# State-space, feed-forward and QKV stages in one program, with QKV's weights and first chunk prepared during the last feed-forward chunk

## The edit

The state-space, feed-forward and QKV stages no longer open blocks of their own. Each returns one function per engine, and one block runs the three in a row, so that only semaphores order them:

```diff
-                with ExitStack() as stage:
-                    s5_stage(nc, scope(stage), sem, psum, a, ident, columns, s5, x, w1_stage, y_first, vec_dram, y_dram)
-            with ExitStack() as stage:
-                ffn_stage(nc, scope(stage), sem, psum, a, ident, columns, w1_stage, y_first, vec_dram, y_dram, z_dram)
-        nc.clear_and_free_semaphores(used)
-        nc.all_engine_barrier()
...
-                qkv_stage(nc, scope(stage), sem, psum, a, ident, columns, raw_weight, first, z_dram, q_dram, k_dram, v_dram)
+            with nc.Block() as block:
...
+                @block.tensor
+                def _(pe):
+                    for stage in (one, two, three):
+                        stage["tensor"](pe)
...
+        nc.clear_and_free_semaphores(used)
+        nc.all_engine_barrier()
```

The state-space stage now runs layer norm, transposes and split for a ninth chunk, the first of the feed-forward stage, and splits the first piece of W1. Its copy of the first y chunk is read back earlier:

```diff
+            if c == B + 1:
+                sp.dma_start(y_first[:, :, :], rows(y_dram, 0)).then_inc(y_first_ld, 16)
...
+            if c == STEPS - 2:
+                act.wait_ge(norm_ready, TT * STEPS)
+                act.wait_ge(w1_ld, 32)
+                act.activation(ahead["w1_hi"][:, :, :], w1_stage[0][:, :, :], ACT.Copy).then_inc(whi_ready, 1)
```

In the feed-forward stage GpSimd splits six of the eight weight pieces instead of five, ScalarE and VectorE one, after the state-space stage has ended on them:

```diff
-    LO_DVE = [(1, 0), (1, 1), (2, 0)]
-    POOL = [(1, 3), (2, 1), (1, 2), (2, 2), (2, 3)]
+    HI_ACT = [(1, 0), (2, 0)]
+    LO_DVE = [(1, 0), (2, 0)]
+    POOL = [(1, 1), (1, 2), (2, 1), (2, 2), (1, 3), (2, 3)]
...
+        state_space["finished"](pool)
+        pool.wait_ge(wlo_dve, 1 + FP)
```

The last feed-forward chunk (16 tiles j) also turns QKV's weight in twelve pieces of four transposes, through the two PSUM banks TR and TR + 1, sorts and turns the biases at j = 14, and ends with the layer norm, transposes and split of QKV's first chunk (i = NCH). ScalarE takes the high part of each piece, VectorE the low one:

```diff
+    UNITS = {4: (0,), 5: (1,), 6: (2,), 7: (3,), 9: (4, 5), 10: (6, 7), 12: (8, 9), 13: (10, 11)}
...
+        def turn_weight(n):
+            part, k = divmod(n, KT)
+            if k == 0:
+                pe.wait_ge(later["w_ld"][part], 16)
+            if n < 2:
+                pe.wait_ge(u_ready, KT * B * NCH + 2)
+            else:
+                pe.wait_ge(later["wlo_ready"], n - 1)
+            for m in range(KT):
+                mm = pe.transpose(psum[:, TR + n % 2, m * P:(m + 1) * P], later["raw"][part][:, m, k * P:(k + 1) * P], ident[:, :])
+            mm.then_inc(later["wt_tp"], 1)
...
+        def back(i, b, following, last=False):
+            c = 2 * i + b
+            for j in range(FT):
+                up(c, j)
+                if last:
+                    for n in UNITS.get(j, ()):
+                        turn_weight(n)
+                    if j == BIAS_AT:
+                        turn_biases()
+                if j == FT - 1 and following:
+                    following((0, 1))
+                if j >= 1:
+                    down(c, j - 1, following if j == FT - 1 else None)
+            down(c, FT - 1)
```

More of the change, by code:

```diff
@@ L419, in s5_stage, with chunk_in @@
     TR, BU, CY = 0, 2, 6
+    def chunk_in(c):
+        return x[c % B] if c < STEPS else y_first
     def rows(dram, c):
@@ L424, in rows @@
         return dram.rearrange("b l d -> (b l) d")[at:at + CH].rearrange("(t p) d -> p t d", p=P)
[L426 to L478, removed]
-                for k in range(KT):
[L480 to L537, removed]
-                    act.activation(u[k % 2][:, :], psum[:, TR + k % 2, :], ACT.Identity, scale=gain[:, k:k + 1], bias=shift[:, k:k + 1]).then_inc(u_ready, 1)
-                    if k == 0 and c >= NU:
-                        act.wait_ge(cy_ready, TT * (c - NU + 1))
-                    act.activation(u_hi[c % NU][:, k, :], psum[:, TR + k % 2, :], ACT.Identity, scale=gain[:, k:k + 1], bias=shift[:, k:k + 1]).then_inc(u_ready, 1)
-            def split_state(c):
-                for n in range(2):
-                    act.wait_ge(state_ready, 2 * c + n + 1)
-                    if n == 0 and c >= B:
-                        act.wait_ge(cy_ready, TT * (c - 1))
-                    act.activation(s_hi[c % B][:, n, :], state[c % B][:, n, :], ACT.Copy).then_inc(shi_ready, 1)
-            take_root(0)
-            normalise(0)
-            take_root(1)
-            modulate(0)
@@ new lines, in tensor, with turn, project_in, project_out @@
+    def tensor(pe):
+        def turn(c, ks):
+            pe.wait_ge(norm_ready, TT * (c + 1))
+            for k in ks:
+                if KT * c + k >= 2:
+                    pe.wait_ge(u_ready, 2 * (KT * c + k - 1))
+                for t in range(TT):
+                    mm = pe.transpose(psum[:, TR + k % 2, t * P:(t + 1) * P], norm[:, t, k * P:(k + 1) * P], ident[:, :])
+                mm.then_inc(tr_ready, 1)
+        def project_in(c):
+            if c >= B:
+                pe.wait_ge(back_ready, 4 * (c - 1))
+            for k in range(KT):
+                pe.wait_ge(ulo_ready, KT * c + k + 1)
+                for n in range(2):
+                    mm = split_matmuls(nc, psum[:, BU + 2 * (c % B) + n, :], s5["b_hi"][:, k, n * P:(n + 1) * P],
+                                       s5["b_lo"][:, k, n * P:(n + 1) * P], u_hi[c % NU][:, k, :], u_lo[c % NU][:, k, :], k == 0, k == KT - 1)
+            mm.then_inc(bu_ready, 1)
+        def project_out(c, ts):
+            b = c % B
+            for t in ts:
+                if t == 0 and c == 0:
+                    pe.wait_ge(clo_ready, 2 * B)
+                    pe.wait_ge(dlo_ready, KT * B)
+                if TT * c + t >= 2:
+                    pe.wait_ge(y_ready, TT * c + t - 1)
+                tok = slice(t * P, (t + 1) * P)
+                out = psum[:, CY + t % 2, :]
+                for n in range(2):
+                    if t == 0:
+                        pe.wait_ge(slo_ready, 2 * c + n + 1)
+                    split_matmuls(nc, out, s_hi[b][:, n, tok], s_lo[b][:, n, tok], c_hi[b][:, n, :], c_lo[b][:, n, :], n == 0, False)
+                for k in range(KT):
+                    mm = split_matmuls(nc, out[:, k * P:(k + 1) * P], u_hi[c % NU][:, k, tok], u_lo[c % NU][:, k, tok],
+                                       d_hi[b][:, k, :], d_lo[b][:, k, :], False, k == KT - 1)
+                mm.then_inc(cy_ready, 1)
+        turn(0, range(KT))
+        for c in range(STEPS):
+            project_in(c)
+            turn(c + 1, (0, 1))
+            if c > 0:
+                project_out(c - 1, (0,))
+            turn(c + 1, (2, 3))
+            if c > 0:
+                project_out(c - 1, range(1, TT))
+        project_out(STEPS - 1, range(TT))
@@ new lines, in ffn_stage @@
+def ffn_stage(nc, sb, sem, psum, a, ident, columns, state_space, ahead, w1_middle, later, stage, y_first, vec_dram, y_dram, z_dram):
+    NP = 4
+    FP = FT // NP
+    w2_hi, w2_lo = [], []
+    for p in range(NP - B):
+        w2_hi.append(sb(f"w2_hi{p}", [P, FP, D], F32R))
+        w2_lo.append(sb(f"w2_lo{p}", [P, FP, D], F32R))
+    w2_hi = w2_hi + ahead["w2_hi"]
+    w2_lo = w2_lo + [sb(f"w2_lo{p}", [P, FP, D], F32R) for p in range(NP - B, NP)]
+    w1_hi, w1_lo = ([ahead[f"w1_{n}"]] + w1_middle[n] + [sb(f"w1_{n}{NP - 1}", [P, KT, FP * P], F32R)] for n in ("hi", "lo"))
@@ L701, in ffn_stage @@
     y = [y_first, stage[1]]
-    norm = sb("ffn_norm", [P, TT, D])
-    gate = [sb(f"ffn_gate{b}", [P, D]) for b in range(B)]
+    norm = ahead["norm"]
+    gate = ahead["gate"]
     stats = sb("ffn_stats", [P, TT, 6])
@@ new lines, in scalar, with split_high, front, split @@
+    def scalar(act):
+        state_space["finished"](act)
+        act.sem_inc(u_ready, KT + 2)
+        act.sem_inc(root_ready, 1)
+        act.sem_inc(g_ready, 2)
+        act.sem_inc(glo_ready, G_FREE)
+        act.sem_inc(down_ready, DOWN_FREE)
+        act.sem_inc(acc_ready, ACC_FREE)
+        def split_high(w, p):
+            wait_loaded(act, w, p)
+            for f in range(FP):
+                act.activation(w2_hi[p][:, f, :], raw(w, p)[:, f, :], ACT.Copy).then_inc(whi_ready, 1)
+        def front(i, b):
+            c = 2 * i + b
+            act.wait_ge(stat, MOMENT_STEPS * (c + 1))
+            act.activation(root[:, :], var[:, :], ACT.Sqrt).then_inc(root_ready, 1)
+        def split(i, b):
+            c = 2 * i + b
+            for k in range(KT):
+                act.wait_ge(tr_ready, KT * c + k + 1)
+                act.wait_ge(ulo_ready, KT * c + k + 1)
+                gain, shift = (V_GAIN_1, V_SHIFT_1) if isinstance(i, int) and i == NCH else (V_GAIN_F, V_SHIFT_F)
+                act.activation(u[k % 2][:, :], psum[:, TR + k % 2, :], ACT.Identity, scale=columns[:, gain, k, b:b + 1],
+                               bias=columns[:, shift, k, b:b + 1]).then_inc(u_ready, 1)
+        def gelu(c, j):
+            act.wait_ge(h_ready, FT * c + j + 1)
+            act.wait_ge(glo_ready, FT * c + j - 1 + G_FREE)
+            act.activation(g[j % 2], psum[:, H + j % 2, :], ACT.Gelu_apprx_tanh, bias=b1_col[:, j:j + 1]).then_inc(g_ready, 1)
+            act.wait_ge(g_ready, FT * c + j + 3)
+            if j == 1:
+                act.wait_ge(acc_ready, TT * c + ACC_FREE)
+            else:
+                act.wait_ge(down_ready, (FT - 1) * c + max(j - NH + 1, 0) + DOWN_FREE)
+            act.activation(h_hi[j % NH][:, :], g[j % 2], ACT.Copy).then_inc(ghi_ready, 1)
+        split_high(*HI_ACT[1])
```

(217 more changed lines are left out.)

1140 lines of the change are left out of this document (515 added, 625 removed).

## The computation

```python
y_mod = _ln(y) * (1 + scale_a[:, None]) + shift_a[:, None]
y = y + gate_a[:, None] * _s5(y_mod, ...)            # complex diagonal recurrence over the tokens
y_mod = (_ln(y) * (1 + scale_c[:, None]) + shift_c[:, None]) * (1 + scale_ff[:, None]) + shift_ff[:, None]
h = jax.nn.gelu(y_mod @ W1 + b1)                     # 512 -> 2048
z = y + gate_ff[:, None] * (h @ W2 + b2)             # 2048 -> 512
...
h = _sln(z, w, ln_g, ln_b, Wg, bg, Wb, bb)           # layer norm, then gamma * ln + beta
qkv = (h @ Wqkv.T + bqkv).reshape(B, N, num_heads, hd, 3)
att = jax.nn.softmax(jnp.einsum('bhqd,bhkd->bhqk', q, k), axis=-1) / D ** 0.5
out = jnp.einsum('bhqk,bhkd->bhqd', att, v) @ Wp.T + bp
h1 = out + z
return _sln(h1, w, ...) + h1
```

## The kernel as it stood

| | |
|---|---|
| time, median of 3 runs | 3102.53 us (3099.68 to 3111.16) |
| profiled execution, its own time | 3103.81 us |
| its span | 3102.0 us |
| mean granted TensorE clock over the span | 0.977 |
| PE (TensorE matmul) busy | 2956.4 us, 95% |
| DVE (VectorE) busy | 2013.7 us, 65% |
| POOL (GpSimd) busy | 1741.9 us, 56% |
| ACT (ScalarE) busy | 1509.9 us, 49% |

### Its profile

How to read it: one execution, slowest core, us unless ns; L and a number is a source line. 1 busy time by engine, 2 the same in 40 slices (tenths; PEclk the granted TensorE clock), 3 DMA queues, 4 the chain that set the end, 5 groups by cost and what they waited for, 6 DMA issues and landing times. The chain is left out here.

```text
span 3102.0 us, 41235 instructions
## 1 busy us (share of the span) xinstructions
PE 2956.4 (95%) x15050; PEld 1937.7 (62%) x15050; DVE 2013.7 (65%) x3567; ACT 1509.9 (49%) x2743; POOL 1741.9 (56%) x742
## 2 busy tenths in 40 slices
PE   4897999999999799999999999999999999999987
PEld 2786878878887687765555555555555555555456
DVE  7864332222221555778888888888888888888448
ACT  3532233232332222146666666666666666666634
POOL 2763210111110211138888888888889888888834
PEclk7998999999999899999999999999999999999989
DMA  5433100000000446375668866687765877666557
GB/s 220 154 136 122 41 22 7 28 28 27 28 14 4 166 181 216 132 186 118 133 129 186 185 133 136 130 185 158 153 137 128 172 163 163 135 132 129 109 198 276
DMA packets 148124, 395.73 MB, mean 128 GB/s; under 512 B 11430, under 2 KB 29354, under 8 KB 127448
## 3 DMA queue, kind: packets, MB, share of 16 engines
q0 software_dynamic: 22608, 164.64, 26.5%
q1 hardware_dynamic: 125322, 228.50, 23.7%
HBM read 144.25 MB, written 83.92 MB: 74 GB/s over the span
## 5 line engine op out<-in xcount | busy, mean ns | idle before, releaser
L1679 ACT ACTIVATE probs<-psum 128x512 f32<-128x512 f32 x2048 | 1053.2, 612 | 551.2 <-PE psum L1597 548.5
L1705 DVE TENSOR_REDUCE part_max<-psum 128x1 f32<-128x512 f32 x1984 | 1219.0, 681 | 123.0 <-PE psum L1582 120.4
L1812 POOL TENSOR_TENSOR pair<-probs 128x2048 f32<-128x2048 f32 x255 | 1194.2, 4714 | 150.5 <-ACT probs L1679 144.9
L1597 PE MATMUL psum<-queries,keys 97*128 97x512 f32 x2048 | 849.7, 417 | 5.2 <-ACT probs L1679 2.8
L1582 PE MATMUL psum<-keys,queries 96*128 96x512 f32 x1984 | 802.5, 405 | 2.8
L1597 PEld LDWEIGHTS psum<-queries,keys 97*128 97x128 f32 x2048 | 386.5, 189 | 341.2 <-issue 210.9
L1609 PE MATMUL psum<-probs,values 128*32 128x512 f32 x4096 | 494.0, 600 | 0.0
L1582 PEld LDWEIGHTS psum<-keys,queries 96*128 96x128 f32 x1984 | 376.8, 190 | 125.5 <-DVE part_max L1705 48.4
L983 DVE TENSOR_TENSOR h_lo<-w_stage,h_hi 128x512 fp32r<-128x512 f32 x128 | 99.5, 777 | 515.8 <-ACT h_hi L918 515.8
L911 ACT ACTIVATE w_stage<-psum,b_col 128x512 f32<-128x512 f32 x128 | 88.1, 689 | 498.2 <-PE psum L38 498.2
L1609 PEld LDWEIGHTS psum<-probs,values 128*32 128x32 f32 x4096 | 107.0, 109 | 234.4 <-ACT probs L1679 136.1
(11 more groups left out here) (312 smaller groups left out, 3733.6 us busy)
## 6 DMA issues: line engine op xcount, KB each, us to landing
pair<-pair POOLq DMA_DIRECT2D x157, 1024.0 KB, 7.3
queries<-q_parts SPq DMA_DIRECT2D x96, 256.0 KB, 5.2
keys<-k_parts SPq DMA_DIRECT2D x42, 512.0 KB, 8.9
x<-in_x_dram SPq DMA_DIRECT2D x8, 1024.0 KB, 7.8
y<-in_x_dram SPq DMA_DIRECT2D x8, 1024.0 KB, 6.1
y_rows<-y SPq DMA_DIRECT2D x8, 1024.0 KB, 4.4
qkv_z<-z_rows SPq DMA_DIRECT2D x8, 1024.0 KB, 5.6
q_parts<-qk_hi SPq DMA_DIRECT2D x32, 256.0 KB, 2.0
```

The source lines that it names most:

```text
L1597: nc.tensor.matmul(psum[:, SC + unit % 3, :], keys[place(count)[0]][0:R + 1, h, kt * P:(kt + 1) * P], queries[count % NQ][0:R + 1, h, :], ...
L1679: act.activation(probs[tile % NPROB][:, h, :], psum[:, SC + unit % 3, :], ACT.Exp).then_inc(exp_ready, 1)
L1705: dve.tensor_reduce(part_max[:, h * TT + qt, kc:kc + 1], max_slot(), AX.X, ALU.max).then_inc(max_read, 1)
L1812: pool.tensor_tensor(pair[number % NPAIR][:, :, :], probs[2 * number % NPROB][:, :, :], probs[(2 * number + 1) % NPROB][:, :, :], ALU.add) ...
```

## Timing with the edit

The kernel now needs 1.6% less time.

The changed kernel takes 3054.1 us (median of 4 runs, 3052.38 to 3054.91) against 3102.2 us before (the median with a fourth run): a ratio of 0.9839, 95% interval 0.9819 to 0.9859. The profiled execution took 3054.9 us, its span is 3053.1 us, 48.9 us less than before.

A forecast was written before the change was run, and what follows sets the result against it. TensorE was taken to bound the three joined stages, except at two seams. From 3102.5 us, savings of 21 and 30 us gave about 3052; the prediction was 3053 us, range 3038 to 3070.

The forecast's parts named there:

- TensorE bounds all three stages and only the seams are open: Joined stages: TensorE busy 675 of 690 us in feed-forward, 16.5 of 17 in state-space; exceptions are the two seams.
- First seam: State-space to feed-forward: preparation moves into the last two state-space chunks; 24 - 1 - 2, about 21 us saved.
- GpSimd gets six weight pieces instead of five; it is busy 88 of 690 us; I expect no wait: Start of the feed-forward stage: one more weight piece on GpSimd was claimed to cause no wait.
- Second seam: Feed-forward to QKV: effective gap 41 us, 10 us of work moved into the last feed-forward chunk; about 30 us saved.
- Nothing behind QKV changes: Everything after QKV, attention onward: claimed unchanged, so no term in the sum.
- The strongest way to end slower: Last feed-forward chunk's two PSUM banks stall TensorE, first chunk's weights late: 60 us lost, 3112 us; slower by over 0.5%: 0.03.

## Review

### Why the prediction was right in its sum and wrong in some of its steps

The main cause of the 48 us: preparation that stood alone between the stages now runs under TensorE's matmuls. Putting QKV's weight turning and first chunk behind the last feed-forward chunk again, in the same single program, cost 27.8 us (about 21, by an estimate, without an accidental 6.6 us collision of VectorE with GpSimd); putting the feed-forward stage's first chunk behind the state-space stage cost 14.2 us. Putting the two block ends back while leaving the work overlapped cost 2.8 us, within the spread of the runs; in its trace the two seams were 1.9 and 2.0 us longer. So what counts is where the work lies, not that it is one program.

Point by point (predicted 3053 us, measured 3054.1):

- TensorE bounds all three stages and only the seams are open: right. Its idle time at the seam ahead of the feed-forward stage and at the one behind it fell from 19.3 and 20.7 us to about 1 and 3 us, and that is most of the gain.
- First seam (state space to feed-forward), 24 us open, 1 us of wait left and 2 us of transposes moved, 21 us forecast: 23.6 us were won up to the first gelu. The 16 transposes took 2.1 us of TensorE as priced, but the state-space stage ended only about 0.5 us later (its last matmul starts at 243.7 instead of 243.2), in part because they filled waits: TensorE waited 0.22 and 1.36 us there before, and 0.46 us now. Of the 23.6 us, 22.4 are the earlier start of the first up projection (245.2 instead of 267.6), the rest is half clock that followed the idle time before.
- "GpSimd gets six weight pieces instead of five; it is busy 88 of 690 us; I expect no wait": this step failed. The first feed-forward chunk became 6.2 us longer (97.9 instead of 91.7 us), so the first seam gave 17.3 us net. The pieces were in time; what was not seen is that GpSimd's operations hold VectorE's, whose results TensorE waits for, and that the change also moved the lift's product (bias times gate) from VectorE to GpSimd. The lift (this product and its sum with the rows), 8.4 us on GpSimd, ran beside VectorE's layer norm, whose scaling took 4.65 us instead of 1.9; the low part that TensorE needed stood behind it, and TensorE idled for 3.56 us and then ran at half clock for about 3 us. With the lift held until the norm was written, the chunk took 93.0 us, with the same GpSimd work. A low part of 0.69 us took 4.4 us beside a weight piece, with the lift held or not, but TensorE waited under 0.5 us behind it, so the weight pieces cost less than the lift. The busy share could not show any of this: the stretch it was read from, 330 to 1020 us, begins after the last weight piece (over at 312.4 us in the kernel before), and in the first chunk itself GpSimd was busy 35.7 of 91.7 us before and 52.0 of 97.9 us after. The rule is stated by the Trainium skill, SBUF — State Buffer, section "Who interferes with whom": a VectorE instruction with two SBUF inputs contends with a GpSimd instruction that reads SBUF, and the second one blocks until the first is done. The trace agrees: the low part, a difference of two SBUF tiles, took 4.42 us beside GpSimd's 4.62.
- Second seam (feed-forward to QKV), 41 us open and 10 us of moved work, 30 us forecast: 32.1 us were won at the seam and 5.7 lost in the last chunk, 26.4 net. The moved work was sized well (5.7 us in the chunk up to its last gelu, 2.3 us of transposes behind it, beside matmuls about 1 us faster: some 9 us). The missing term is a TensorE wait of 2.9 us for starting counts that QKV's VectorE and GpSimd streams gave only once they had finished the feed-forward stage, with 2.8 us lost to half clock behind it. With TensorE giving these counts itself the seam was 6.1 us shorter; that and the held lift together took the kernel to 3046.8 us.
- Not forecast at all: 6.3 us over chunks 2 to 7, from up-projection matmuls 0.227 instead of 0.233 us apart. The new layout put their moving tile at another place in SBUF; moving the high and low part of that tile by 32 bytes (and the tiles behind them by 64) gave the old pace back, and the kernel took 3062.0 us, 7.9 us more.
- "Nothing behind QKV changes": right within the noise. From the first exponential of attention to the end the trace is 1.3 us longer than before, and runs with the same instructions there differ by up to 5 us.
- The strongest way to end slower, twelve pieces through two PSUM banks stalling TensorE: it did not happen. TensorE was busy for all 86.91 us of that stretch at full clock.

The sum came out within 1 us by luck, because the misses cancelled: about 6 us lost in the first chunk and 4 at the second seam, against 6 from the tile's place and nearly 3 at the first seam.

### What to carry to other kernels

Read a seam between stages from the idle time of the bounding engine, and move the chain that fills it under the last matmuls of the stage before; whether the stages then share a program matters little. When work is put on GpSimd, look at what VectorE does in the very same microseconds, not at busy shares of the stage, and least of all of a stretch that leaves those microseconds out. A new memory layout is a change of its own: compare the spacing of matmuls that were not touched before crediting the rest.

### What the runs showed of the hardware

- The same 128x512 matmuls at full clock start 0.227 or 0.233 us apart, depending on the SBUF place of their moving tile: median durations of 389 ns with the tile at byte 99168 of a partition, 395 ns with it 32 bytes further on, and 394 ns in the kernel before, at byte 197760. The kernel with the tile moved by 32 bytes took 7.9 us longer. Which relation of the addresses matters is open.
- GpSimd holds VectorE for whole instructions: a 0.42 us cast took 7.04 us beside a 6.92 us memset of one partition, ending 0.3 us after the memset. The Trainium skill, SBUF — State Buffer, section "Who interferes with whom", names casts among the VectorE operations that can take the pair of ports shared with GpSimd; the 7.04 us agree.
- An idle 2.94 us of TensorE was followed by 6.1 us at half clock (1.2 of 2.4 GHz; granted clock 0.50 from 992 to 996 us), so it cost nearly twice its length; one of 3.56 us, ending at 312.1 us, was followed by a granted clock of 0.57 from 313 to 316 us.
- Two meetings of all engines, with no work left alone between the stages, cost 2.8 us in all, within the spread of the runs; in the trace the two seams were 1.9 and 2.0 us longer, with one wait of TensorE of 5.85 us instead of 2.94.
